# GpSimd clears the values first, ScalarE the exact Q buffer; the last residual is added by TensorE

**Profile.** How to read it: one execution, slowest core, us unless ns; L and a number is a source line. 1 busy time by engine, 2 the same in 40 slices (tenths; PEclk the granted TensorE clock), 3 DMA queues, 4 the chain that set the end, 5 groups by cost and what they waited for, 6 DMA issues and landing times.

```text
span 134.7 us, 4938 instructions; the slowest of 8 cores (131.5 to 134.7 us)
## 1 busy us (share of the span) xinstructions
PE 119.8 (89%) x2055; PEld 91.9 (68%) x2055; DVE 97.0 (72%) x258; ACT 58.3 (43%) x129; POOL 58.6 (44%) x83
## 2 busy tenths in 40 slices
PE   5849999969999999999899899998988996999920
PEld 1743567757767677767787678877977885869810
DVE  6676496766879978998848953993998209965581
ACT  3233357424564556554435435157565103363100
POOL 8647882551114253346900000296434306496341
PEclk9985699999999999999999999999999999999995
DMA  3870013231720222211000014940000199202002
GB/s 76 183 237 12 0 39 117 56 117 39 168 49 30 63 66 63 58 35 34 7 0 5 5 31 156 310 140 0 0 0 5 33 209 349 37 2 78 0 0 78
DMA packets 9433, 9.72 MB, mean 72 GB/s; under 512 B 2610, under 2 KB 6964, under 8 KB 9412
## 3 DMA queue, kind: packets, MB, share of 16 engines
q1 hardware_dynamic: 9408, 9.41, 25.5%
q10 hardware_dynamic: 4, 0.00, 0.0%
HBM read 7.74 MB, written 0.56 MB: 62 GB/s over the span
## 4 chain that ended last, share of the span: by engine, by line
PE 63%; DVE 16%; DMA 6%; POOL 5%; issue 5%; ACT 3%; POOLq 1%; DVEq 0%; ACTq 0%
PE bank_b L576 19%; PE bank_o L576 14%; PE bank_kv L576 14%; PE bank_a L576 9%; DMA gate_b<-gate_dram 5%; POOL hid L505 3%; PE bank_kv L631 3%; PE bank_m L576 2%; DVE kvs L1074 2%; DVE gated_u L1226 2%; POOL rstd L498 2%; DVE gated_g L1223 1%; PE bank_m L633 1%; DMA gate_dram<-gate_rows 1%; DVE rowmax L1092 1%
## 5 line engine op out<-in xcount | busy, mean ns | idle before, releaser
L505 POOL TENSOR_TENSOR hid<-probs,gated_u 128x512 f32<-128x512 f32 x15 | 19.4, 1299 | 36.0 <-ACT probs L980 34.3
L1092 DVE TENSOR_REDUCE rowmax<-bank_a 128x4 bf16<-128x512 f32 x32 | 20.5, 683 | 4.2 <-PE bank_a L576 4.0
L926 ACT ACTIVATE probs<-bank_b 128x512 f32<-128x512 f32 x32 | 17.4, 595 | 13.7 <-PE bank_b L576 13.7
L980 ACT ACTIVATE probs<-gated_g 128x512 f32<-128x512 f32 x16 | 10.1, 629 | 22.7 <-DVE gated_g L1223 22.7
L473 POOL TENSOR_SCALAR perm<-table_later,wins 128x64 f32<-128x64 f32 x12 | 5.4, 448 | 27.9 <-DVE beats L1085 27.9
L576 PEld LDWEIGHTS bank_kv<-w_sb,hid 128*128 128x128 f32 x108 | 14.2, 191 | 2.1 <-POOL hid L505 1.1
L576 PE MATMUL bank_kv<-w_sb,hid 128*128 128x128 f32 x108 | 15.3, 278 | 0.3 <-POOL hid L505 0.3
L576 PE MATMUL bank_b<-qbd_hl,kt_hi 32*128 32x256 f32 x128 | 15.5, 318 | 0.0
L576 PE MATMUL bank_a<-q_hl,w_hi 128*128 128x512 f32 x36 | 12.0, 414 | 1.1 <-DVE gated_u L1226 1.1
L576 PE MATMUL bank_b<-q_hl,w_hi 128*128 128x512 f32 x36 | 12.0, 414 | 0.0
L576 PEld LDWEIGHTS bank_o<-probs,vals 128*32 128x32 f32 x512 | 7.9, 109 | 5.4 <-issue 4.8
(11 more groups left out here) (159 smaller groups left out, 297.2 us busy)
## 6 DMA issues: line engine op xcount, KB each, us to landing
gate_b<-gate_dram SPq DMA_DIRECT2D x16, 256.0 KB, 7.3
gate_b<-in_w SPq DMA_DIRECT2D x6, 192.0 KB, 3.6
qbd_hl<-q_hl SPq DMA_DIRECT2D x8, 112.0 KB, 2.5
w_sb<-in_w SPq DMA_DIRECT2D x3, 192.0 KB, 2.4
xn_sb<-in_x SPq DMA_DIRECT2D x2, 256.0 KB, 5.5
out_y<-xn_sb SPq DMA_DIRECT2D x4, 128.0 KB, 1.9
xt_sb<-in_x_t SPq DMA_DIRECT2D x2, 192.0 KB, 4.7
table_later<-in_consts SPq DMA_DIRECT2D x1, 256.0 KB, 4.2
```

Source lines behind the costliest of these rows:

```text
L505: pool.tensor_tensor(hid[:, n % 2, :], silu_g[:, n % 2], gated_u[:, n % 2], ALU.mult).then_inc(routed_ready, 1)
L926: act.activation(probs[:, i % 2, PER_BANK * g:PER_BANK * (g + 1)].rearrange("p h q -> p (h q)"), bank_b[g][:], ACT.Exp, scale=SCALE).then_ ...
L980: act.activation(silu_g[:, n % 2], branch, ACT.Silu).then_inc(silu_done, 1)
L1092: dve.tensor_reduce(rowmax[:, i % 2, g], bank_a[g][:].rearrange("p (a j) -> p a j", a=PAIRS), AX_X, ALU.max).then_inc(max_ready, 1)
```

**Timings so far.**

| | before |
|---|---|
| median of 3 runs (lowest to highest) | 136.18 us (135.75 to 137.35) |
| the profiled execution's own time | 136.55 us |
| its span, core 3, the slowest | 134.7 us |
| spans of the cores 0 to 7 | 131.5, 133.7, 133.7, 134.7, 132.1, 134.1, 133.4, 134.4 us |
| busy: PE, DVE, ACT, POOL | 119.8, 97.0, 58.3, 58.6 us |
| chain that ended last: PE, DVE, DMA, POOL, ACT | 63%, 16%, 6%, 5%, 3% |
| chain: four down products into one bank at full rate | 0.45 us |

**Task.**

```python
# per core: 2 of the 16 sequences, T = 512 tokens, C = 128, 16 heads of size 8
q, k, v = (x @ Wq.T + bq), (x @ Wk.T + bk), (x @ Wv.T + bv)      # split into heads
key_scores = x @ Wks + bks                                       # one score per key
masked = where(causal, key_scores, -inf)
top_k_idx = min(top_k(masked, 64).indices, pos)                  # 64 keys per query, shared by the heads
probs = softmax(q . k[top_k_idx] / sqrt(8))
x = layernorm(x + (probs . v[top_k_idx]) @ Wo.T + bo)            # the result is x1 below

scores = softmax(x @ gate_w.T)                                   # 8 experts, the best 2 per token
out = (silu(x @ w1s) * (x @ w3s)) @ w2s                          # the shared expert
for e in the token's best 2:
    xe = x * scores[e]
    out += (silu(xe @ w1[e]) * (xe @ w3[e])) @ w2[e]
x = layernorm(x + out)                                           # z2 below is x + out
```

**Change tried.** GpSimd clears `vals` as its first large work and no longer clears sequence 0's part of `qbd_hl`. ScalarE clears that part, in four activations that copy zeros: one ahead of its bias copies and three behind them. For unit 1, TensorE multiplies the identity with x1 into the two down banks ahead of the gate transposes, as the first write of the accumulation, and the down products then add to it. At the end VectorE takes the moments and the normalised values straight from the banks, without the sum `z2`, and adds epsilon itself, where GpSimd did it; GpSimd keeps the power. The declarations of the semaphores are left out of the diff: `hl_zeroed` becomes one semaphore per sequence, and `last_z_ready` goes.

```diff
...
@@ -407,7 +407,7 @@
             sp.wait_ge(bf_zeroed, 1)
             for s in range(SEQS):
                 sp.wait_ge(q_lo_done, nth_q(s, 1))
-                sp.wait_ge(hl_zeroed, s + 1)
+                sp.wait_ge(hl_zeroed[s], 1 if s else SLOTS)
                 for h in range(SLOTS):
                     sp.dma_start(qbd_hl[slot_rows(h), s, h, FIRST:NBLK].rearrange("p k v q -> p (k v q)").bitcast(F32),
                                  q_hl[slot_rows(h), s, FIRST:NBLK].rearrange("p k v q -> p (k v q)").bitcast(F32)
...
@@ -454,7 +454,7 @@
             pool.memset(minus_half[:], -0.5).then_inc(half_set, 1)
             pool.memset(eps[:], EPS).then_inc(half_set, 1)
             pool.memset(too_many[:], -(KEEP - 0.5) * BIG).then_inc(half_set, 1)
-            pool.memset(qbd_hl[:, 0, :, FIRST:NBLK].rearrange("p h k v q -> p h (k v q)").bitcast(F32), 0.0).then_inc(hl_zeroed, 1)
+            pool.memset(vals[:], 0.0).then_inc(vals_zeroed, 1)
             pool.wait_ge(wkvs_in, 16)
             pool.tensor_copy(in_rows(wkvs_sb[:, 0:C]), by_head_dim(wkvs_in_sb[:, 0:C])).then_inc(wkvs_ready, 1)
             pool.tensor_copy(wkvs_sb[:, C:KVS], wkvs_in_sb[:, C:KVS]).then_inc(wkvs_ready, 1)
...
@@ -518,7 +518,6 @@
                 pool.wait_ge(q_lo_done, nth_q(s, 0))
                 spread_exact(s, 1)
 
-            pool.memset(vals[:], 0.0).then_inc(vals_zeroed, 1)
             pool.wait_ge(first_in, 16)
             for i in range(TURNS + 2):
                 s, k = turn_of(i)
...
@@ -535,7 +534,7 @@
                 if i == 1:
                     spread_values(1, 1)
                     spread_next_bf(1)
-                    pool.memset(qbd_hl[:, 1, :, FIRST:NBLK].rearrange("p h k v q -> p h (k v q)").bitcast(F32), 0.0).then_inc(hl_zeroed, 1)
+                    pool.memset(qbd_hl[:, 1, :, FIRST:NBLK].rearrange("p h k v q -> p h (k v q)").bitcast(F32), 0.0).then_inc(hl_zeroed[1], 1)
                 if 1 <= i and turn_of(i - 1)[1] + 2 <= NCAND:
                     spread_values(turn_of(i - 1)[0], turn_of(i - 1)[1] + 2)
                 if i == 12:
...
@@ -565,8 +564,6 @@
                     shift_of(1, 0, negated, rstd_ready, shift_ready)
             for half in range(HALVES):
                 tiles = slice(2 * half, 2 * half + 2)
-                pool.wait_ge(last_mv_ready, half + 1)
-                pool.tensor_tensor(var[:, 1, tiles], mv[:, 1, tiles, 1], eps[:, tiles], ALU.add).then_inc(last_var_done, 1)
                 pool.wait_ge(last_var_done, half + 1)
                 pool.tensor_tensor(rstd[:, 1, tiles], var[:, 1, tiles], minus_half[:, tiles], ALU.pow).then_inc(last_rstd_ready, 1)
 
...
@@ -816,7 +813,7 @@
                     pe.wait_ge(kt_lo_ready, nth(SEQS - 1, NCAND))
                 for t in range(UT):
                     last = mm(down_bank(u, t), hid[:, n % 2, t * P:(t + 1) * P], w2_sb[:, ORDER[e], :],
-                              start=e == 0 and (t == 0 or u == 1 and t == 2), stop=e == NE - 1)
+                              start=n == 0 and t == 0, stop=e == NE - 1)
                     if n == N_UP - 1 and t == 1:
                         last.then_inc(half_done, 1)
                 last.then_inc(down_done, 1)
...
@@ -867,6 +864,13 @@
             project_out(0, TILES - 1)
             up(2)
             project_out(1, TILES - 1)
+            def add_x1():
+
+                pe.wait_ge(x1_ready[1], 1)
+                for half in range(HALVES):
+                    bank_ = (bank_kv[1], bank_o)[half]
+                    mm(bank_[:, 0:2 * C], ident, x1[:, 1, 2 * half:2 * half + 2, :].rearrange("p t c -> p (t c)"), stop=False)
+
             for n in range(N_UP):
                 if 1 <= n and n + 2 < N_UP:
                     up(n + 2)
...
@@ -876,6 +880,7 @@
                     gate_logits(1)
                 down(n)
                 if n == 5:
+                    add_x1()
                     turn_gates(1)
 
         @block.scalar
...
@@ -886,10 +891,21 @@
 
             act.wait_ge(half_set, 3)
             act.activation(warm[:], eps[:], ACT.Exp)
+
+            def zero_exact(h):
+
+                half = (NBLK - FIRST) * QB
+                act.activation(qbd_hl[:, 0, h, FIRST:NBLK].rearrange("p k v q -> p (k v q)").rearrange("p (a f) -> p a f", a=2),
+                               idle_bf[:, 0:half].unsqueeze(1).to_broadcast([P, 2, half]), ACT.Copy).then_inc(hl_zeroed[0], 1)
+
+            act.wait_ge(idle_zeroed, 1)
+            zero_exact(0)
             act.wait_ge(bias_done, 1)
             act.activation(bias_all[:], bank_m[:, 0:KVS], ACT.Copy).then_inc(bias_ready, 1)
             act.wait_ge(bias_new_zeroed, 1)
             act.activation(bias_new[KEEP:P, :], bank_m[KEEP:P, 0:KVS], ACT.Copy).then_inc(bias_new_ready, 1)
+            for h in range(1, SLOTS):
+                zero_exact(h)
             act.wait_ge(bq_ready, 1)
 
             def queries_hi(s, part):
...
@@ -1152,21 +1168,19 @@
                     dve.wait_ge(y_ready, 1)
                 else:
                     dve.wait_ge(down_done, N_UP)
-                bank_ = (bank_kv[1], bank_o)[half]
-                dve.tensor_tensor(z2[:, 1, tiles], bank_[:, 0:2 * C].rearrange("p (t c) -> p t c", c=C), x1[:, 1, tiles],
-                                  ALU.add).then_inc(last_z_ready, 1)
-                dve.wait_ge(last_z_ready, half + 1)
                 for t in (2 * half, 2 * half + 1):
-                    dve.bn_stats(stats[:, 1, t, :], z2[:, 1, t, :]).then_inc(last_stats_done, 1)
+                    dve.bn_stats(stats[:, 1, t, :], down_bank(1, t)).then_inc(last_stats_done, 1)
                 dve.wait_ge(last_stats_done, 2 * (half + 1))
                 for t in (2 * half, 2 * half + 1):
                     last = dve.bn_aggr(mv[:, 1, t, :], stats[:, 1, t, :])
                 last.then_inc(last_mv_ready, 1)
+                dve.wait_ge(last_mv_ready, half + 1)
+                dve.tensor_scalar(var[:, 1, tiles], mv[:, 1, tiles, 1], EPS, None, ALU.add).then_inc(last_var_done, 1)
 
             def last_norm(half):
                 dve.wait_ge(last_rstd_ready, half + 1)
                 for t in (2 * half, 2 * half + 1):
-                    last = dve.tensor_scalar(y_sb[:, 1, t, :], z2[:, 1, t, :], mv[:, 1, t, 0:1], rstd[:, 1, t:t + 1],
+                    last = dve.tensor_scalar(y_sb[:, 1, t, :], down_bank(1, t), mv[:, 1, t, 0:1], rstd[:, 1, t:t + 1],
                                              ALU.subtract, ALU.mult)
                 last.then_inc(last_y_ready, 1)
```

More of the change, by code:

```diff
@@ L256, in post_ln_layer @@
         bq_rows_ready, bq_done, bq_ready = sem("bq_rows_ready"), sem("bq_done"), sem("bq_ready")
-        bf_zeroed, hl_zeroed, wkvs_ready = sem("bf_zeroed"), sem("hl_zeroed"), sem("wkvs_ready")
+        bf_zeroed, hl_zeroed, wkvs_ready = sem("bf_zeroed"), [sem("hl_zeroed0"), sem("hl_zeroed1")], sem("wkvs_ready")
         bias_ready, bias_new_zeroed, bias_new_ready = sem("bias_ready"), sem("bias_new_zeroed"), sem("bias_new_ready")
@@ L273, in post_ln_layer @@
         gate_step, lsub_ready, gate_ready = sem("gate_step"), sem("lsub_ready"), sem("gate_ready")
-        half_done, last_z_ready, last_stats_done = sem("half_done"), sem("last_z_ready"), sem("last_stats_done")
+        half_done, last_stats_done = sem("half_done"), sem("last_stats_done")
         last_mv_ready, last_var_done, last_rstd_ready = sem("last_mv_ready"), sem("last_var_done"), sem("last_rstd_ready")
```

**After the run.** The kernel now needs 0.97% less time.

| | before | after |
|---|---|---|
| median of 19 runs (lowest to highest) | 136.18 us (135.45 to 137.50) | 134.72 us (133.90 to 135.61) |
| ratio, 95% interval | | 0.9903 (0.9878 to 0.9927) |
| span of the slowest core in the profiled execution | 134.7 us | 132.9 us |
| spans of the cores 0 to 7 in it | 131.5, 133.7, 133.7, 134.7, 132.1, 134.1, 133.4, 134.4 | 129.7, 131.9, 132.8, 127.9, 132.1, 128.0, 132.9, 128.0 |

The kernel is faster by 1.46 us, about 1.0%. The spans show more than the time does: three cores gained six us and more, while the slowest of the eight, which alone counts, gained 1.8 us.

A forecast was written before the change was run, and what follows sets the result against it. The prediction took the path's start and tail on the slowest core as what the change moves: 136.2 - 1.2 (start) - 0.7 (tail) = 134.3 us, 8 times in 10 between 132.7 and 135.8 us.

The forecast's parts named there:

- Its two parts: Start and tail of the path: 1.2 us off the slowest core at the start, net 0.7 us at the tail.
- that TensorE would be busy with its own products until ScalarE's clears are done: Start: ScalarE's three clears end near 8.4 us on core 3; TensorE has other products until about then.
- what late clears would cost: Start, late biases: clears ending near 9.9 us hold keys and queries back by 1.2 us and more.
- the better chance to a gain of over 1%: Whole kernel: faster by over 1% 0.65, within 1% 0.31, slower by over 1% 0.04.
- The tail: 0.7 us expected: Two VectorE sums of 0.4 us and GpSimd's 0.29 us sum go; VectorE's additions cost about 0.4 us; net 0.7.
- The identity products: 0.45 us, free in TensorE's wait of 0.71 us for the gates: Ahead of the gate transposes: products of 512 columns, about 0.45 us, fit into TensorE's 0.71 us wait.
- The start: 1.2 us expected on the slowest core: Start: VectorE's sum ends 1.9 us earlier on core 3, 0.5 us on core 7; 1.2 us counted for the slowest.
- TensorE's rate, which the prediction put at nothing: TensorE's products at the start: the prediction names no change of their rate and counts no time for it.
- That GpSimd's clear stretches VectorE's sum of keys and values: Start: the sum, begun at 6.06 us, ends at 8.48 together with GpSimd's clear; the same form later takes 0.42 us.
- The strongest way to slower: 136.8 us, where ScalarE's clears hold a core with late biases back: Start, as on core 7: keys and queries held back 1.2 us and more, only the tail's 0.7 regained; 136.8 us.

The follow-up runs named there:

- more opening products: The changed kernel with eight instead of five of TensorE's opening products on zeros; 135.19 us, ratio 0.9949 to the kernel before.

**Why the prediction was right, and where it was not.**

The prediction was 134.3 us, between 132.7 and 135.8, and the time is 134.72 us. Its two parts and their signs were right. The start was sized too large for the slowest core, and two of its steps were wrong: that TensorE would be busy with its own products until ScalarE's clears are done, and what late clears would cost. It gave the better chance to a gain of over 1%; the medians differ by 1.07% and the ratio by 0.97% (0.73 to 1.22), so on which side of that line the gain lies isn't decided.

**The main cause.** The kernel gained 1.46 us by two gains of about 0.7 us each. In the start GpSimd's clear of the values no longer runs beside VectorE's cast of the identity, so VectorE's first work ends up to 2.4 us earlier: with the start changed alone the kernel took 135.52 us against 136.21. In the tail VectorE no longer adds the residual to the down products: with the tail changed alone it took 135.35 us against 136.21, and 135.15 against 135.80 when it was repeated. The two ratios multiply to 0.989, and the whole change has 0.990. With the changed kernel's clear of the values moved back to its old place, and nothing else, the time was 135.44 us: the start's gain was gone.

**The tail: 0.7 us expected.** The stretch from the first VectorE instruction behind the down products to the last normalised tile fell from 4.12 to 3.40 us, 0.72 us. The terms were these: two sums of 0.42 and 0.39 us and GpSimd's sum of 0.29 us gone, two sums of epsilon of 0.17 us added, and the normalising of a pair 0.73 us from the banks in place of 0.60 us, while the moments stayed at 0.49 us for a pair. This step held.

**The identity products: 0.45 us, free in TensorE's wait of 0.71 us for the gates.** These products, by which TensorE adds the residual, took 0.88 us from their first start to the transposes', not 0.45, and began before VectorE's last gate instruction was half done; the transposes started 0.05 us behind the gates, as before (0.06). The size was missed, the conclusion held.

**The start: 1.2 us expected on the slowest core.** This is the term that was mis-sized: the start alone gave 0.7 us of the time and 0.5 us of the slowest span, though the mean span of the eight cores fell by 1.5 us (132.62 to 131.08). Two kinds of core are to be told apart, by when the load of the biases ends. Where it ends early, VectorE's sum of keys and values ended 2.4 us earlier on core 3 (8.48 to 6.11), but TensorE's first coarse product (of the rough scores of the keys) came only 1.5 us earlier (10.37 to 8.91). Where it ends late, the sum ended 0.5 us earlier (8.27 to 7.78), as the prediction had it for such a core, and the first coarse product 0.1 us earlier (10.32 to 10.21). The prediction named this small gain and then counted 1.2 us for the slowest.

**TensorE's rate, which the prediction put at nothing.** Four of the eight cores also took 0.91 us in place of 1.65 for the query products of 384 columns, and had spans of 127.9 to 129.7 us; the other four had 131.9 to 132.9. Three of the four are the cores that gained six us and more, which doesn't count, since the time is that of the slowest core. That one isn't always one with late biases: one with early biases and the lower rate had 132.8 us, against 132.9 for the slowest.

**That TensorE has products of its own until ScalarE's clears are done.** This is the step that failed. On core 3 TensorE waited 1.35 us for the copy of the keys, which stands behind the clears, and on the slowest core 0.34 us. With the three clears moved behind the second sequence's keys the time was 134.07 us, 0.65 us less than with the whole change, and the mean span 0.72 us shorter.

**That GpSimd's clear stretches VectorE's sum of keys and values.** The time lost was read rightly, but the sum was not the instruction held. The cast of the identity ahead of it was, 2.75 us in place of 0.22, ending 0.08 us behind GpSimd's clear; on a core where the sum began only 0.08 us ahead of the cast's end, it took its 0.41 us. The Trainium skill, "SBUF — State Buffer", section "Who interferes with whom", says that a VectorE cast can enter a mode that takes the port pair shared with GpSimd, and that one of the two then fully blocks. The trace agrees: 2.75 us for the cast. Not every instruction is held: beside GpSimd's later clear of 3.09 us VectorE's reductions from PSUM took 1.29 us for two, the same as elsewhere.

**The strongest way to slower: 136.8 us, where ScalarE's clears hold a core with late biases back.** The delay came about, the query copy at 9.53 us against 8.43 on a like core before. It cost 0.34 us and not 1.2, since TensorE was busy with its own products until 9.87 us (10.21 less a wait of 0.34). The sum had ended 0.5 us earlier than on the like core, and that more than made up for it: the first coarse product came at 10.21 us, 0.1 us earlier.

**What to carry to other kernels.**

- An instruction that the timeline shows as stretched may only stand behind the one that is held: compare its duration on cores where it starts later, and look at what ended at the same moment on the other engine.
- Look for what VectorE does beside a long clear on GpSimd. Here a cast stood beside it, and moving the clear ahead of the cast was worth 0.7 us of 136.
- Where the time is that of the slowest of several cores, size a gain on the core that has it least, not on the one in the page: here the mean core gained 2.1 us (132.62 to 130.51) and the time 1.5.
- A clear moved to another engine is free only where nobody waits for what stands behind it there. Here three clears ahead of ScalarE's first copies cost 0.5 us or more of the time against the same clears behind them.

**What the runs showed of the hardware.**

TensorE has two rates in the first twenty us, and the granted clock in the records doesn't always tell them apart. Two rows of the busy times by stretch after the change, core 1 and then core 2; the columns are the stretch, its length, the busy time and number of instructions of PE, PEld, DVE, ACT and POOL, the granted clock, DMA share and GB/s.

```profile
11.00:14.00 3.00, 3.00 (x9) 1.20 (x10) 2.67 (x8) 0.52 (x3) 1.88 (x4) 1.00 0.00 0
...
11.00:14.00 3.00, 3.00 (x9) 1.26 (x8) 2.30 (x8) 0.68 (x4) 2.26 (x5) 0.50 0.00 0
```

Core 2's record is 0.50 (1.2 GHz) and core 1's is 1.00 (2.4 GHz), but both took 1.65 us for the 384-column query products, and core 3, at 1.00 as well, 0.91 us. Just before its first coarse product TensorE had waited 0.98 us on core 2, 0.34 us on core 1 and 1.35 us on core 3, so the wait doesn't decide it. Durations of a known product are the surer sign. The Trainium skill, "TensorE: Matmul & The Clock Gate", section "Seeing it yourself", warns that the clock events of a trace have been seen to be unreliable; core 1 agrees. The Trainium skill, same page, section "What's actually happening", says that the moment of the rise differs from run to run of one kernel; that fits the counts of cores at 0.91 us in the profiled executions: none before, none and none with the tail alone, six with the start alone, four with the whole change, two with the values cleared late, six with ScalarE's clears late, four with more opening products. More full-rate cores mostly go with an earlier start, but not only: with more opening products the first coarse product came at 9.79 to 10.23 us, about as before, and still four cores had the rate. What decides on one core isn't shown by these runs.
